# Attention results and mixed values on column halves and diagonal quarters of TensorE, in a fused state-space and attention kernel

## The diff under test

A result of `attend` is made on two column halves: its weights (the turned probabilities) go in 64 columns at a time, the first half into partitions 0 to 63, the second into 64 to 127, with the values whole as the moving side. In `mix` each product is made on two diagonal quarters, rows and columns 0 to 63 and then 64 to 127; the weights and the mask that `spread` makes have half the columns, since the other quarters were zero. Ahead of the quarters of a step stands one product over all rows whose result is overwritten. The tile `bd` now lies inside `bdo`; before it was the other way round. Nearly all entries of the table of steps get other times; a part of them is shown.

```diff
-    mv = np.stack([(low // 16 == s) & (q == qq) & (low // 8 % 2 == b)
-                   for s in range(2) for qq in range(4) for b in range(2)], 1)
+    mv = np.stack([(low // 16 == s) & (q % 2 == qq) & (low // 8 % 2 == b)
+                   for s in range(2) for qq in range(2) for b in range(2)], 1)
...
-        bd = sb("bd", [P, 2, 8, 8, H])
-        bdo = bd[:, :, :, :, :].rearrange("p n a c h -> p (n a c h)").rearrange("p (r k e) -> p r k e", k=8, e=NE)
+        bdo = sb("bdo", [P, 32, 8, NE])
+        bd = bdo[:, 0:16].rearrange("p r k e -> p (r k e)").rearrange("p (n a c h) -> p n a c h", n=2, a=8, c=4)
...
-        plan(12.5, ("A0", "spread", 1))
-        plan(13.0, ("A0", "mix", 1), scalar=12.5)
-        plan(6.0, ("A0", "put", 1))
-        plan(14.0, ("A0", "spread", 2))
-        plan(13.5, ("A0", "mix", 2))
+        plan(11.0, ("A0", "spread", 1))
+        plan(12.5, ("A0", "mix", 1), scalar=13.0)
+        plan(10.5, ("A0", "put", 1))
+        plan(13.0, ("A0", "spread", 2))
+        plan(13.0, ("A0", "mix", 2), scalar=13.5)
...
-        plan(4.0, ("M1", "chunk", 0), scalar=2.0, sync=1.5)
-        plan(5.0, ("M1", "times_c", 0))
+        plan(4.5, ("M1", "chunk", 0), scalar=0.5, sync=3.0)
+        plan(5.5, ("M1", "times_c", 0))
...
                     pe.wait_ge(s_bd.sem, s_bd.at(k, f + 1))
+                    nc.tensor.matmul(X[0:DH, 0:DH], P2[:, 8 * rc, :], ident[:, 0:DH], start=True, stop=True)
                     for r in range(8):
-                        last = nc.tensor.matmul(X[:, r * DH:(r + 1) * DH],
-                                                bd[:, f % 2, r, :, :].rearrange("p a h -> p (a h)"),
-                                                P2[:, 8 * rc + r, :], start=True, stop=True)
+                        for half in range(2):
+                            rows = slice(half * DH, (half + 1) * DH)
+                            last = nc.tensor.matmul(X[rows, r * DH:(r + 1) * DH],
+                                                    bd[rows, f % 2, r, :, :].rearrange("p a h -> p (a h)"),
+                                                    P2[rows, 8 * rc + r, :], start=True, stop=True)
...
                 for it in range(2):
+                    o = ((h % 4) * 2 + it) * DH
                     for jt in range(2):
-                        o = ((h % 4) * 2 + it) * DH
-                        last = nc.tensor.matmul(O[:, o:o + DH], PTs[:, i % 2, jt, it * P:(it + 1) * P],
-                                                v[:, s, jt * H + h, :], start=(jt == 0), stop=(jt == 1))
+                        for half in range(2):
+                            t = it * P + half * DH
+                            last = nc.tensor.matmul(O[half * DH:(half + 1) * DH, o:o + DH], PTs[:, i % 2, jt, t:t + DH],
+                                                    v[:, s, jt * H + h, :], start=(jt == 0), stop=(jt == 1))
...
-                    nc.vector.tensor_tensor(bd[:, f % 2], grow(mixT[:, 8 * rc:8 * rc + 8, :], 2, 8),
-                                        grow(grow(mask_v[:, 8 * half:8 * half + 8], 1, 8), 3, H), ALU.mult).then_inc(s_bd.sem, 1)
+                    nc.vector.tensor_tensor(bd[:, f % 2], grow(mixT[:, 8 * rc:8 * rc + 8, :], 2, 4),
+                                        grow(grow(mask_v[:, 4 * half:4 * half + 4], 1, 8), 3, H), ALU.mult).then_inc(s_bd.sem, 1)
```

More of the change, by code:

```diff
@@ L76, in build @@
         gate_dram = nc.dram_tensor("gate_rows", [2, NSEQ, DM], F32).ap()
-        cst = sb("cst", [P, P + 16 + 8 + 8 + 2])
+        cst = sb("cst", [P, P + 8 + 8 + 8 + 2])
         ident = cst[:, 0:128]
[L81 to L85, removed]
+        mask_v = cst[:, 128:136]
+        mask_o = cst[:, 136:144]
+        thr = cst[:, 144:152]
+        minus_half = cst[:, 152:153]
+        one = cst[:, 153:154]
         w_in = sb("w_in", [P, 2 * DI])
@@ L250, in plan @@
                     PLAN[e].append((at.get(e, time), step))
-        plan(0.5, ("M2", "gate"), sync=1.0)
+        plan(0.5, ("M2", "gate"), sync=2.5)
         plan(0.5, ("M1", "start"))
-        plan(0.5, ("M2", "project"))
-        plan(2.0, ("M2", "residual"), sync=14.0, gpsimd=6.0)
-        plan(3.0, ("M2", "scale"))
+        plan(1.0, ("M2", "project"))
+        plan(2.5, ("M2", "residual"), sync=12.5, gpsimd=9.5)
+        plan(4.0, ("M2", "scale"))
         plan(3.5, ("M2", "transpose"))
         plan(0.0, ("A2a", "attn", 0))
-        plan(2.0, ("A2a", "store", 0, 3))
-        plan(2.0, ("A2a", "read", 0))
+        plan(3.5, ("A2a", "store", 0, 3))
+        plan(4.5, ("A2a", "read", 0))
         plan(6.5, ("A2a", "spread", 0))
@@ L264, in build @@
         plan(10.0, ("A2a", "z", 0, 2), scalar=10.5)
-        plan(11.0, ("A2a", "z", 0, 3), scalar=10.5)
-        plan(11.5, ("A2a", "out", 0), sync=20.5)
-        plan(4.0, ("A0", "gates", 0))
+        plan(10.5, ("A2a", "z", 0, 3))
+        plan(11.5, ("A2a", "out", 0), vector=12.0, sync=16.0)
+        plan(4.0, ("A0", "gates", 0), scalar=4.5)
         plan(4.5, ("A0", "gates", 1))
         plan(6.0, ("A0", "rank", 1))
-        plan(8.5, ("A0", "rank", 2))
-        plan(8.5, ("A0", "rank", 3))
@@ L272, in build @@
-        plan(8.5, ("A0", "rank", 4))
-        plan(8.5, ("A0", "rank", 5))
+        plan(6.5, ("A0", "rank", 2))
+        plan(7.0, ("A0", "rank", 3))
+        plan(7.0, ("A0", "rank", 4))
+        plan(8.0, ("A0", "rank", 5))
         plan(8.5, ("A0", "rank", 6))
-        plan(9.5, ("A0", "rank", 7))
-        plan(9.5, ("A0", "top2"), scalar=8.5)
+        plan(9.0, ("A0", "rank", 7))
+        plan(9.5, ("A0", "top2"), scalar=7.5)
         plan(5.5, ("A0", "values", 0))
-        plan(2.0, ("A0", "keep", 0))
@@ L279, in build @@
-        plan(6.5, ("A0", "values", 1))
-        plan(3.0, ("A0", "keep", 1))
+        plan(4.5, ("A0", "keep", 0))
+        plan(7.0, ("A0", "values", 1), scalar=6.5)
+        plan(6.0, ("A0", "keep", 1))
         plan(8.0, ("A0", "values", 2))
-        plan(3.0, ("A0", "keep", 2))
+        plan(8.0, ("A0", "keep", 2))
         plan(8.5, ("A0", "values", 3))
-        plan(3.5, ("A0", "keep", 3))
-        plan(10.0, ("A0", "turn"))
-        plan(4.5, ("A0", "refetch"))
+        plan(9.5, ("A0", "keep", 3))
@@ L287, in build @@
+        plan(11.0, ("A0", "turn"))
+        plan(9.5, ("A0", "refetch"))
         plan(11.0, ("A0", "spread", 0))
-        plan(12.0, ("A0", "mix", 0), scalar=11.5)
-        plan(5.5, ("A0", "put", 0))
-        plan(12.5, ("A0", "spread", 1))
-        plan(13.0, ("A0", "mix", 1), scalar=12.5)
-        plan(6.0, ("A0", "put", 1))
-        plan(14.0, ("A0", "spread", 2))
-        plan(13.5, ("A0", "mix", 2))
-        plan(6.5, ("A0", "put", 2))
-        plan(14.5, ("A0", "spread", 3))
-        plan(14.0, ("A0", "mix", 3), scalar=14.5)
@@ L298, in build @@
-        plan(8.5, ("A0", "put", 3))
-        plan(14.5, ("A0", "spread", 4))
[L300 to L304, removed]
+        plan(12.0, ("A0", "mix", 0))
+        plan(11.0, ("A0", "put", 0))
+        plan(11.0, ("A0", "spread", 1))
+        plan(12.5, ("A0", "mix", 1), scalar=13.0)
+        plan(10.5, ("A0", "put", 1))
@@ L305, in build @@
+        plan(13.0, ("A0", "spread", 2))
+        plan(13.0, ("A0", "mix", 2), scalar=13.5)
+        plan(10.5, ("A0", "put", 2))
+        plan(13.5, ("A0", "spread", 3))
+        plan(14.0, ("A0", "mix", 3))
+        plan(12.0, ("A0", "put", 3))
+        plan(14.5, ("A0", "spread", 4))
+        plan(14.5, ("A0", "mix", 4))
+        plan(28.0, ("A0", "put", 4))
+        plan(15.0, ("A0", "spread", 5))
+        plan(16.0, ("A0", "mix", 5))
+        plan(24.5, ("A0", "put", 5))
         plan(16.0, ("A0", "spread", 6))
-        plan(17.5, ("A0", "mix", 6), scalar=18.0)
@@ L307, in build @@
-        plan(16.5, ("A0", "put", 6))
+        plan(17.5, ("A0", "mix", 6), scalar=18.5)
+        plan(23.5, ("A0", "put", 6))
         plan(16.5, ("A0", "spread", 7))
         plan(19.0, ("A0", "mix", 7), scalar=19.5)
[L310 to L314, removed]
-        plan(16.5, ("M0", "transpose"))
-        plan(17.0, ("A2b", "attn", 1), sync=28.0)
@@ L317, in build @@
[L317 to L324, removed]
-        plan(20.5, ("A2b", "spread", 1))
-        plan(21.0, ("A2b", "z", 1, 0), scalar=21.5)
-        plan(17.0, ("M0", "project", 0))
-        plan(22.5, ("A2b", "z", 1, 1), scalar=23.5)
@@ L329, in build @@
[L329 to L339, removed]
+        plan(26.0, ("A0", "put", 7))
@@ new lines, in build @@
+        plan(15.0, ("A0", "fetch", 0))
+        plan(31.5, ("A0", "fetch", 1))
+        plan(0.0, ("M0", "norm"))
+        plan(13.0, ("M0", "scale"))
+        plan(16.5, ("M0", "transpose"))
+        plan(16.0, ("A2b", "attn", 1), sync=16.5)
+        plan(26.5, ("A2c", "store", 0, 0))
+        plan(26.5, ("A2c", "store", 0, 1))
+        plan(31.5, ("A2c", "store", 0, 2))
+        plan(4.5, ("A2b", "store", 1, 0))
+        plan(8.5, ("A2b", "store", 1, 1))
+        plan(10.5, ("A2b", "store", 1, 2))
@@ new lines, in build @@
+        plan(15.0, ("A2b", "store", 1, 3))
```

(68 more changed lines are left out.)

## The program it belongs to

```python
w, sel = jax.lax.top_k(gate_v, K)                       # K = 2 of E = 8
mix_v = jnp.einsum('bthk,bthke->bthe', sigmoid(w), one_hot(sel, E))
proj_v = jnp.einsum('btc,edc->bted', x, Wv)             # DH = 64 per expert
v = jnp.einsum('bthe,bted->bhtd', mix_v, proj_v)        # H = 16 heads
probs = softmax(einsum('bhid,bhjd->bhij', q * scale, k))
attn = jnp.einsum('bhij,bhjd->bihd', probs, v)
mask_o = one_hot(top_k(gate_o, K)[1], E).sum(axis=3)
res = jnp.einsum('bthe,bthd,efd->bthf', mask_o, attn, Wo)
```

## Baseline

| | before |
|---|---|
| median time | 1413.19 us |
| profiled execution: its own time | 1418.36 us |
| its span | 1416.6 us |
| PE busy (matmul) | 1263.3 us (89%), 8967 instructions |
| PEld busy (weight load) | 921.5 us (65%) |
| DVE busy | 1099.0 us (78%) |
| ACT busy | 907.6 us (64%) |
| chain that ended last | PE 63%, DVE 15%, ACT 10%, issue 9% |

### Its profile

One profiled execution on the slowest core, in us unless ns is written; L12 is line 12 of the kernel. 1 busy time (PEld: TensorE's weight loads), 2 busy tenths in 40 slices (PEclk: granted clock), 3 DMA queues, 4 the chain that ended last, 5 costly groups with the idle time before them and its releaser, 6 DMA issues.

```text
span 1416.6 us, 26680 instructions
## 1 busy us (share of the span) xinstructions
PE 1263.3 (89%) x8967; PEld 921.5 (65%) x8967; DVE 1099.0 (78%) x1379; ACT 907.6 (64%) x2285; POOL 16.3 (1%) x20
## 2 busy tenths in 40 slices
PE   2567579999999999999999999999999999999884
PEld 1222256677766677667776777667667777688774
DVE  3499888989898988889887988789887979563221
ACT  2434336785777667785768577775778567567562
POOL 0000000000000000000000000000000000000000
PEclk9977779999999999999999999999999999999996
DMA  3322263545754454546555464555654575338303
GB/s 86 99 90 80 96 137 114 127 119 137 162 136 127 118 153 122 115 120 155 141 130 135 120 170 110 140 98 137 161 117 120 126 173 136 73 87 162 62 16 59
DMA packets 242753, 168.76 MB, mean 119 GB/s; under 512 B 175296, under 2 KB 212400, under 8 KB 242608
## 3 DMA queue, kind: packets, MB, share of 16 engines
q1 hardware_dynamic: 242608, 166.92, 49.2%
HBM read 120.21 MB, written 46.68 MB: 118 GB/s over the span
## 4 chain that ended last, share of the span: by engine, by line
PE 63%; DVE 15%; ACT 10%; issue 9%; DMA 1%; SPq 1%; DVEq 0%; ACTq 0%; POOL 0%
PE Y L636 12%; PE O L746 11%; PE S L722 8%; PE X L677 8%; PE Q L711 7%; PE PT L732 6%; DVE nmax L1211 3%; DVE bx L1093 2%; ACT Pm L930 2%; PE X L688 2%; DVE beats L1135 2%; PE X L615 2%; ACT bd L919 2%; DVE bx L1104 1%; ACT PTs L937 1%
## 5 line engine op out<-in xcount | busy, mean ns | idle before, releaser
L930 ACT ACTIVATE Pm<-S,nmax 128x256 f32<-128x256 f32 x512 | 238.2, 476 | 172.7 <-DVE nmax L1211 172.6
L1211 DVE TENSOR_REDUCE nmax<-S 128x2 f32<-128x512 f32 x256 | 171.2, 683 | 176.3 <-PE S L722 171.3
L1097 DVE TENSOR_TENSOR_SCAN bx<-dA,bx 128x1024 f32<-128x1024 f32 x128 | 293.4, 2292 | 16.1 <-ACT dA L859 2.9
L636 PE MATMUL Y<-bx,cst 128*128 128x512 f32 x512 | 260.1, 639 | 23.3 <-DVE bx L1104 23.2
L746 PEld LDWEIGHTS O<-v,PTs 128*128 128x128 f32 x2048 | 257.5, 194 | 32.6 <-issue 30.0
L746 PE MATMUL O<-v,PTs 128*128 128x64 f32 x2048 | 264.1, 273 | 0.0
L732 PE MATMUL PT<-cst,Pm 128*128 128x128 f32 x1024 | 161.1, 280 | 29.4 <-ACT PTs L937 28.9
L732 PEld LDWEIGHTS PT<-cst,Pm 128*128 128x128 f32 x1024 | 116.5, 143 | 102.3 <-issue 96.4
L859 ACT ACTIVATE dA<-dt,a_neg 128x510 f32<-128x510 f32 x256 | 168.6, 721 | 17.8 <-DVE bx L1097 14.3
L636 PEld LDWEIGHTS Y<-bx,cst 128*128 128x128 f32 x512 | 95.4, 201 | 127.1 <-issue 92.9
L937 ACT ACTIVATE PTs<-PT 128x512 f32<-128x512 f32 x256 | 153.9, 601 | 13.7 <-PE PT L732 12.5
(11 more groups left out here) (125 smaller groups left out, 1238.3 us busy)
## 6 DMA issues: line engine op xcount, KB each, us to landing
Bb<-bc_rows SPq DMA_DIRECT2D x64, 512.0 KB, 4.4
Cb<-bc_rows SPq DMA_DIRECT2D x64, 512.0 KB, 4.8
mixed_rows<-V SPq DMA_DIRECT2D x64, 256.0 KB, 3.8
v<-mixed_rows SPq DMA_DIRECT2D x64, 256.0 KB, 6.0
attn_rows<-attn SPq DMA_DIRECT2D x64, 256.0 KB, 2.5
A2b<-attn_rows SPq DMA_DIRECT2D x64, 256.0 KB, 5.8
proj_rows<-V SPq DMA_DIRECT2D x32, 256.0 KB, 2.1
P<-proj_rows SPq DMA_DIRECT2D x32, 256.0 KB, 5.9
```

Of the source, the lines that this page charges most:

```text
L636: last = nc.tensor.matmul(Y[m][:, :], ident, bx[:, c % 3, j, :], start=False, stop=(c >= NCH - 2 and j == 1))
L930: last = nc.scalar.activation(Pm[:, i % 2, it, :], S[i % 2][:, it * L:(it + 1) * L], ACT.Exp, bias=nmax[:, i % 2, it:it + 1], accum_out=ls ...
L1097: nc.vector.tensor_tensor_scan(flat, dA[:, c % 2].rearrange("p j s t -> p (j s t)"), flat, 0.0, ALU.mult, ALU.add).then_inc(s_scan.sem, 1)
L1211: nc.vector.tensor_reduce(nmax[:, i % 2, :], S[i % 2][:, :].rearrange("p (i j) -> p i j", i=2), AX.X, ALU.max, negate=True).then_inc(s_mx. ...
```

## Forecast, written ahead of the run

TensorE was taken to bound the steady loop until VectorE does. With both nearly equal, 140 us become 127, 9% less over some 1150 us of the span, so about 105 us go: 1310 us, between 1262 and 1358.

## Measured

New time over old: 0.9544, so faster.

The changed kernel took 1350.47 us (median of 4 runs, 1347.8 to 1351.2), beside 1414.41 us for the kernel before on the same chip: 64 us less, a ratio of 0.9544 with a 95% interval of 0.9523 to 0.9565. The forecast was 1310 us, between 1262 and 1358.

What follows compares the result with a forecast made beforehand.

Steps and rivals of the forecast that it cites:

- Halves side by side: In attend and mix: two column halves run at once as in `z`, 35 ns an instruction; sixteen instructions a head take 0.56 us.
- The size of the blocks: On TensorE: results save 256 x 0.48 = 123 us, mix 64 x 0.75 = 48 us; 171 us at most, 140 to 170 expected.
- VectorE as the next limit: In the steady loop: spread saves VectorE 33 us; both engines, equally loaded, are 92 to 94% busy, 127 us for 140.

## Review

### Why the prediction had the right side and the wrong size

**What moved the time.** The kernel went from 1414.4 to 1350.5 us mainly because TensorE, busy for 97% of the steady loop, got shorter blocks. One change after the other, starting from the kernel before (1415.3 us beside these runs): with the new order of the steps alone it took 1401.0 us; with the shorter spread on VectorE as well 1404.4 us, no gain; with the mixed values on quarters as well 1371.8 us; with the attention results on column halves as well, 1350.5 us. So the order is worth 14 us, the quarters 33 and the halves 21. The shares hang on each other: the new products under the old order gave 1384.7 us, 34 us more than under the new one.

**Halves side by side: right.** The prediction took from the output step, which worked on column halves already, that two halves run at once. From start to start a head's results fell from 0.84 to 0.61 us; with all instructions of one half put before those of the other, the same work took 0.90 us and the kernel 1397.2 us. A head was forecast at 0.56 us and a mix step at 1.2 us; they came out at 0.61 and 1.35 us.

**The size of the blocks: wrong, and the first cause of the miss.** The prediction priced a head before at 1.04 us and a mix step at 1.95 us, group busy time divided by count, and so expected 123 us from the results and 48 us from the mix, 140 to 170 us with an allowance. Busy time counts a block to its modelled end, when the next one has long begun: the next block started 0.84 us after a head's results began and 1.74 us after a mix step did (medians). Added up from start to start over a body of 32 heads, with the order of the steps held the same (the kernel with the new order alone, against a body of the changed kernel without a jump), the results went from 28.8 to 19.7 us and the mix from 14.3 to 10.8 us. Blocks behind a block on halves start their successor later: the turns of the probabilities and the products of Q went from 31.6 to 34.3 us. TensorE's body without idle time went from 149.3 to 140.1 us, 9.2 us, or 74 us over eight bodies: half of what was forecast. PE busy time fell by 1263.3 - 1176.6 = 87 us, but 18 of these came with the new order alone (1245.3 us).

**VectorE as the next limit: it matters, but was priced too high.** The prediction expected 33 us less of VectorE, and that with both engines at the same load each would be busy for only 92 to 94%, so that 140 us of the loop become 127, 9% less. VectorE fell by 33.6 us. TensorE was busy for 133 of 140 us, 95%, and with the loop written out for 136 of 140, 97% as before, beside a VectorE at 92%. So the two engines held each other up less than assumed; a body took 148.9 to 150.2 us where it had taken 156.6 to 157.0, 4 to 5% less, and 143.8 us with the loop written out, 8% less.

What the shorter spread is worth depends on TensorE. With whole products everywhere the short spread took 1404.4 us and the long one 1401.0 us, nothing gained; with results on halves it bought 9 us; in the changed kernel a spread made twice, 42 us more of VectorE, cost 35 us (the second write also waits for the first). The quarters beside the long spread were not run.

**A wait that was not foreseen: the loop's jump.** The halves took about 51 us of blocks from TensorE and gave 21. At each of the three jumps back of the loop TensorE now stood for 3.2 to 3.5 us and then ran at the 1.2 GHz level for some microseconds. In the changed kernel with the loop written out that wait was gone and the time 1333.1 us: the jump costs 17 us. With results whole there is no wait of this kind at the jump, and a body with a jump in it takes 150.4 to 151.0 us beside 150.5 us for the written-out body ahead of the loop. So the jump's cost is charged to the halves: against 1371.8 us they would be worth 39 us, an estimate, since whole results with the loop written out were not run. The prediction assumed that time saved in a body shortens every body alike; the halves took 5 to 6 us off the bodies next to the loop's jumps and 0.3 to 1.5 us off the three with one in them. The remaining 12 us of the 51 were not isolated. One trace of each shows the two ends hardly shorter: from the first mix step to the second body's, and behind the last body's first mix step, where TensorE is busy for 94% and 77%, the written-out kernel saves only 1 us each.

The Trainium skill, page "Runtime: NRT & Kernel Launch", section "Instruction fetch mechanics", says that a taken branch to a place outside what is fetched ahead stalls until the target has been fetched. The written-out kernel agrees that the jump is what stalls; that the same loop with whole results jumps without a wait is not in that rule, and no run here shows a fetch as the cause.

**The order of the steps: not priced.** The forecast gave the new table no time of its own; alone it was worth 14 us, and with the new products 34 us. It made up for part of the overestimated blocks. Why it helps was not isolated.

So the answer stood inside the range, 8 us from its upper end, partly by luck: savings on TensorE priced twice too large and an unseen jump on one side, engines that held each other up less than assumed and an unpriced order on the other.

### What to carry to other kernels

Price a block of pipelined matmuls from its start to the next block's start in the timeline, not from busy time divided by count, and add up a whole body, since the blocks behind a changed one can become longer. Where two engines are nearly full, watch both: here the relief of VectorE alone bought nothing, and more work on it beside the shorter TensorE cost 35 us. After a block has become shorter, look at the places that come once per iteration, the loop's jump above all, and try the loop written out before a releaser named by the profile is believed.

### What the runs showed of the hardware that was not expected

- Two column halves of 64 take 38 ns an instruction when they alternate (0.61 us / 16) and 56 ns when one half's instructions follow each other (0.90 us / 16); a whole load of 128 columns with the same 64 moving columns took 105 ns (0.84 us / 8). So halves one after the other were no faster here than whole products.
- At the jump back of the loop TensorE went on without a wait of 3 us with eight records per head in its results, and stood for 2.9 to 3.7 us with sixteen. It is not the length of the last block in time: with the halves apart that block took 0.90 us, longer than whole products, and the waits were 2.9 to 3.4 us all the same. The kernels with results on halves have 11015 matmul records or more, those without wait 8967 and 10119 (one of 8967 waited 1.0 us at one jump); whether the number of instructions behind the jump or of those queued before it decides is open.
- The profile put ScalarE's exponentials down as the releaser of the waits of about 3 us in all but one of the places read. With the jump taken away the wait went, with ScalarE's order unchanged, and TensorE started the product in question 1.5 us before the exponentials that had been named (705.77 and 707.26 us).
